# Two attentions with a PE row group per head and wider maxima, and a head mixing wholly on VectorE

## What was changed

In blocks 1 and 3 the query and key rows of every head are written by DMA to device memory as groups of 32 rows (block 1) or 64 (block 3): one row for the maximum, then the three high and low parts; a phase at the start fills the row of ones and the blank rows. The attention loads such groups, so that each head lies on rows of its own, and its matmuls name that row group. A maximum covers two banks (two heads), the exponentials one; the maxima are transposed over all 128 columns and subtracted from the queries in one operation over 128 rows. The loops are unrolled, and the mask is gone. Block 1 projects 64 key columns instead of 256. In head mixing all products move to VectorE, features lie outside heads in the buffers, the division comes after the sum, and GpSimd only adds the bias to X. The core of the diff, mostly the new lines:

```diff
+                    Qs, Ks, hd, blank, stacked = stack
+                    for n, piece in enumerate(blank):
+                        e.wait_ge(piece, 16)
+                    for n, (b, (dst, half, m)) in enumerate((b, x) for b in range(B) for x in tiles):
+                        e.wait_ge(fm_lo, n + 1)
+                        to, parts = (Qs, (0, 0, 1)) if dst is q else (Ks, (0, 1, 0))
+                        rows = rows_of(dst)
+                        heads = rows // hd
+                        for j, part in enumerate(parts):
+                            e.dma_start(to[b, heads * half:heads * (half + 1), 1 + hd * j:1 + hd * (j + 1), :],
+                                        dst[part][0:rows, at_of(dst, b, half), :].bitcast(F32)).then_inc(stacked[b], 16)
...
+    plan = []
+    for u in range(-2, NU + 1):
+        ahead = [("max", u + 1, i) for i in range(NM // 2, NM)] + [("max", u + 2, 0), ("turn", u, 0)] + \
+            [("max", u + 2, i) for i in range(1, NM // 2)]
+        plan += [x for x in ahead if x[0] == "turn" or 0 <= x[1] < NU]
+    number = {item: n for n, item in enumerate(plan)}
...
+            qt, g0 = divmod(2 * i, G)
+            out = claim(e, ("max", u, i))
+            for n, g in enumerate((g0, g0 + 1)):
+                rows = slice(R * g, R * g + KU)
+                e.matmul(out[:, n, :], QA[rows, u % 4, qt * P:(qt + 1) * P], KA[rows, u % 4, :],
+                         start=True, stop=True, tile_position=(R * g, 0)).then_inc(sm_ready, 1)
...
+            to = MX[:, u % 2, qt, :].rearrange("p (g r) -> p g r", g=G)[:, g0:g0 + 2, 0]
+            e.tensor_reduce(to, SM[:, number["max", u, i] % 2], AXX, ALU.max).then_inc(mx_done, 1)
...
+            out = claim(e, ("turn", u, 0))
+            if live(u + 1):
+                e.wait_ge(mx_done, (u + 2) * NM)
+                for qt in range(4):
+                    mm = e.transpose(out[:, 0, qt * P:(qt + 1) * P], MX[:, (u + 1) % 2, qt, :], core.ident[:])
+                mm.then_inc(mt_ready, 1)
+            if live(u - 1):
+                e.wait_ge(ot_done, u)
+                for qt in range(4):
+                    mm = e.transpose(out[:, 1, qt * P:(qt + 1) * P], OT[:, (u - 1) % 2, qt * P:(qt + 1) * P], core.ident[:])
+                mm.then_inc(to_ready, 1)
+
+        def dve_turn(e, u):
+            out = SM[:, number["turn", u, 0] % 2]
+            if live(u + 1):
+                e.wait_ge(mt_ready, u + 2)
+                e.tensor_tensor(QA[:, (u + 1) % 4, :], QA[:, (u + 1) % 4, :].bitcast(F32), out[:, 0, :],
+                                ALU.subtract).then_inc(m_done, 1)
...
+            n = u * n_st + 4 * s + a
+            need(e, exp_done, n - 2)
+            g, kt = part(a, s)
+            rows = slice(R * g, R * g + KU)
+            e.matmul(ST[:, n % 3, :], KA[rows, u % 4, kt * P:(kt + 1) * P], QA[rows, u % 4, :],
+                     start=True, stop=True, tile_position=(R * g, 0)).then_inc(st_ready, 1)
...
+            e.activation(PT[:, s % 2, a, :], ST[:, n % 3, :], ACT.Exp).then_inc(exp_done, 1)
...
+                    e.dma_start(QA[:, u % 4, :].bitcast(F32), Qs[b, G * h:G * h + G].rearrange("g r s -> (g r) s")
+                                ).then_inc(q_in[u % 4], 16)
+                    if shared:
+                        for g in range(G):
+                            e.dma_start(KA[R * g:R * g + R, u % 4, :].bitcast(F32), Ks[b, h]).then_inc(k_in[u % 4], 16)
+                    else:
+                        e.dma_start(KA[:, u % 4, :].bitcast(F32), Ks[b, G * h:G * h + G].rearrange("g r s -> (g r) s")
+                                    ).then_inc(k_in[u % 4], 16)
...
+                for u in range(-2, NU + 1):
+                    if G == 4:
+                        between = [[4], [5], [6], [7], [8], ["turn"], [9], [10, 11]]
+                    else:
+                        between = [[2], [3], [4], ["turn", 5]]
+                    for s in range(NS):
+                        for half in range(2):
+                            for a in (2 * half, 2 * half + 1):
+                                pe_scores(e, u, s, a)
+                            for x in between[2 * s + half]:
+                                if x == "turn":
+                                    pe_turn(e, u)
+                                else:
+                                    pe_max(e, u + 1 + x // NM, x % NM)
+                        pe_pv(e, u if s else u - 1, s - 1 if s else NS - 1)
...
-        def av_product(e, t, lo, hi):
-
-            shape = [P, hi - lo, HD, H]
-            a = SC[:, t % NB, lo:hi].unsqueeze(2).broadcast_to(shape)
-            v = VV[:, t % NB].rearrange("p (t d) -> p d t", t=H).unsqueeze(1).broadcast_to(shape)
-            out = AVP[:, t % 2].rearrange("p (h d t) -> p h d t", h=H, d=HD)[:, lo:hi]
-            return e.tensor_tensor(out, a, v, ALU.mult)
...
-                        av_product(e, t, 0, pool_heads(t)).then_inc(av_done, 1)
...
+                def rotate(t):
+                    e.wait_ge(rt_done, t + 1)
+                    need(e, prd_done, t - 1)
+                    tc = RT[:, t % 2, 0, :].rearrange("p (g r h) -> p r g h", r=2, h=H)
+                    ts = RT[:, t % 2, 1, :].rearrange("p (g r h) -> p r g h", r=2, h=H)
+                    r = RO[:, t % 2].rearrange("p (g r h) -> p r g h", r=2, h=H)
+                    e.tensor_tensor(r[:, 0], tc[:, 0], ts[:, 1], ALU.subtract)
+                    e.tensor_tensor(r[:, 1], ts[:, 0], tc[:, 1], ALU.add).then_inc(ro_done, 1)
+
+                def qk_products(t):
+                    e.wait_ge(ro_done, t + 1)
+                    need(e, sc_ready, t - 1)
+                    qv = RO[:, t % 2, 0:D].rearrange("p (d h) -> p d h", h=H).unsqueeze(3).broadcast_to([P, HD, H, H])
+                    kv = RO[:, t % 2, D:2 * D].rearrange("p (d t) -> p d t", t=H).unsqueeze(2).broadcast_to([P, HD, H, H])
+                    e.tensor_tensor(PRD[:, t % 2].rearrange("p d (h t) -> p d h t", h=H), qv, kv,
+                                    ALU.mult).then_inc(prd_done, 1)
+
+                def shift(t):
+                    s = t % 2
+                    sc = sc_ps[:, s, 0:H * H].rearrange("p (h t) -> p h t", h=H)
+                    e.wait_ge(sc_ready, t + 1)
+                    need(e, rc_done, t - 1)
+                    e.tensor_reduce(mx[:, s], sc, AXX, ALU.max).then_inc(mx_done, 1)
+                    e.wait_ge(mx_done, t + 1)
+                    need(e, av_done, t - (NB - 1))
+                    e.tensor_tensor(SC[:, t % NB], sc, mx[:, s].unsqueeze(2).broadcast_to([P, H, H]),
+                                    ALU.subtract).then_inc(sub_done, 1)
+
+                def sums(t):
+                    s = t % 2
+                    e.wait_ge(exp_done, t + 1)
+                    need(e, rc_done, t - 1)
+                    e.tensor_reduce(sm[:, s], SC[:, t % NB], AXX, ALU.add).then_inc(sm_done, 1)
+                    e.wait_ge(sm_done, t + 1)
+                    need(e, o_done, t - 1)
+                    e.reciprocal(rc[:, s], sm[:, s]).then_inc(rc_done, 1)
+
+                def av_products(t):
+                    e.wait_ge(v_done, t + 1)
+                    shape = [P, H, HD, H]
+                    a = SC[:, t % NB].unsqueeze(2).broadcast_to(shape)
+                    v = VV[:, t % NB].rearrange("p (d t) -> p d t", t=H).unsqueeze(1).broadcast_to(shape)
+                    need(e, av_summed, t)
+                    e.tensor_tensor(AVP[:].rearrange("p (h d t) -> p h d t", h=H, d=HD), a, v, ALU.mult).then_inc(av_done, 1)
+
+                def av_sums(t):
+                    e.wait_ge(av_done, t + 1)
+                    need(e, o_done, t)
+                    e.tensor_reduce(AVS[:], AVP[:].rearrange("p (h d t) -> p h d t", h=H, d=HD), AXX,
+                                    ALU.add).then_inc(av_summed, 1)
+
+                def divide(t):
+                    e.wait_ge(av_summed, t + 1)
+                    e.wait_ge(rc_done, t + 1)
+                    need(e, stored[t % 2], 16 * (t // 2))
+                    e.tensor_tensor(OO[:, t % 2].rearrange("p (h d) -> p h d", h=H), AVS[:],
+                                    rc[:, t % 2].unsqueeze(2).broadcast_to([P, H, HD]), ALU.mult).then_inc(o_done, 1)
+
+                for i in range(NT + 3):
                     if i < NT:
+                        rotate(i)
+                    if 0 <= i - 1 < NT:
+                        shift(i - 1)
+                    if i < NT:
+                        qk_products(i)
+                    if 0 <= i - 2 < NT:
+                        sums(i - 2)
+                        av_products(i - 2)
+                    if 0 <= i - 3 < NT:
+                        divide(i - 3)
+                    if 0 <= i - 2 < NT:
+                        av_sums(i - 2)
```

(186 more changed lines are left out.)

271 lines of the change are left out of this document (64 added, 207 removed).

## The program it belongs to

```python
# block 1: 32 query heads of 8 features; 8 key/value heads, each shared by 4 query heads
sim = jnp.einsum('bghnc,bhsc->bghns', q, k)      # q = x @ Wq / sqrt(32)
o = jnp.einsum('bghns,bhsc->bghnc', softmax(sim), v)
# block 3: 16 heads of 16 features
attn = softmax(jnp.einsum('gqd,gkd->gqk', q, k) / sqrt(16))
ctx = jnp.einsum('gqk,gkd->gqd', attn, v)
# block 4: per token, 16 heads attend to the 16 heads of the same token (after rope)
qk = jnp.einsum('bshd,bstd->bsht', q, k) / sqrt(16)
out = jnp.einsum('bsht,bstd->bshd', softmax(qk), v)
```

## Baseline

| engine | busy us | share of the span | instructions |
|---|---|---|---|
| TensorE, matmul (PE) | 1879.9 | 82% | 9294 |
| TensorE, weight load (PEld) | 1282.7 | 56% | 9294 |
| VectorE (DVE) | 1671.7 | 73% | 2860 |
| ScalarE (ACT) | 868.0 | 38% | 1593 |
| GpSimd (POOL) | 793.9 | 35% | 808 |

### Its profile

One profiled execution on the slowest core, in us unless ns is written; L12 is line 12 of the kernel. 1 busy time (PEld: TensorE's weight loads), 2 busy tenths in 40 slices (PEclk: granted clock), 3 DMA queues, 4 the chain that ended last, 5 costly groups with the idle time before them and its releaser, 6 DMA issues. The chain is left out here.

```text
span 2284.3 us, 30486 instructions
## 1 busy us (share of the span) xinstructions
PE 1879.9 (82%) x9294; PEld 1282.7 (56%) x9294; DVE 1671.7 (73%) x2860; ACT 868.0 (38%) x1593; POOL 793.9 (35%) x808
## 2 busy tenths in 40 slices
PE   7899999996979899899916899989988555307898
PEld 5455555554867766566505455557856444307786
DVE  3788888866656636666454899974469999986676
ACT  2366666654523322233212466653332121003321
POOL 0532323313121232100081433340258878755101
PEclk9799999997989989999958899999988776757899
DMA  2111111110000181212120222210000000011000
GB/s 91 42 29 34 28 28 34 28 56 17 1 8 1 43 351 51 76 61 61 47 69 10 63 54 52 54 40 17 1 6 3 5 14 17 5 23 65 5 15 19
DMA packets 86711, 92.70 MB, mean 41 GB/s; under 512 B 44865, under 2 KB 66881, under 8 KB 84674
## 3 DMA queue, kind: packets, MB, share of 16 engines
q1 hardware_dynamic: 82210, 78.44, 12.0%
q0 software_dynamic: 4384, 12.78, 1.7%
HBM read 45.22 MB, written 20.81 MB: 29 GB/s over the span
## 5 line engine op out<-in xcount | busy, mean ns | idle before, releaser
L527 DVE TENSOR_REDUCE l0a_MX_s<-l0a_SM 128x1 f32<-128x512 f32 x512 | 334.6, 688 | 45.1 <-PE l0a_SM L515 41.9
L566 ACT ACTIVATE l0a_PT<-l0a_ST 128x1024 f32<-128x1024 f32 x256 | 248.3, 1021 | 168.6 <-PE l0a_ST L555 168.6
L1691 POOL TENSOR_TENSOR l3a_AVP_s<-l3a_SC_s,l3a_VV_s 128x3840 f32<-128x3840 f32 (+1 forms) x16 | 217.9, 13622 | 73.0 <-DVE l3a_OO_s L1834 73.0
L678 POOL TENSOR_TENSOR l0a_KA_s<-l0a_KR,l0a_mask_s 128x512 fp32r<-128x512 f32 x128 | 129.1, 1039 | 313.3 <-DMA l0a_KR<-l_k_hi_s 302.8
L1739 PE MATMUL l3a_sc<-l3a_PRD_s,ident 128*128 128x256 f32 x512 | 138.4, 437 | 114.9 <-DVE l3a_PRD_s L1799 114.9
L515 PE MATMUL l0a_SM<-l0a_KA_s,l0a_QA 96*128 96x512 f32 x512 | 201.6, 440 | 11.0 <-POOL l0a_KA_s L678 11.0
L1739 PEld LDWEIGHTS l3a_sc<-l3a_PRD_s,ident 128*128 128x128 f32 x512 | 113.2, 224 | 137.0 <-DVE l3a_PRD_s L1799 117.9
L527 DVE TENSOR_REDUCE l2a_MX_s<-l2a_SM 128x1 f32<-128x512 f32 x256 | 166.9, 687 | 12.5 <-PE l2a_SM L515 7.4
L515 PEld LDWEIGHTS l0a_SM<-l0a_KA_s,l0a_QA 96*128 96x128 f32 x512 | 96.3, 193 | 138.7 <-DVE l0a_MX_s L527 89.0
L566 ACT ACTIVATE l2a_PT<-l2a_ST 128x1024 f32<-128x1024 f32 x128 | 127.4, 1022 | 95.2 <-PE l2a_ST L555 95.2
L555 PE MATMUL l0a_ST<-l0a_QA,l0a_KA_s 128*128 128x512 f32 x512 | 161.1, 397 | 0.0
(11 more groups left out here) (474 smaller groups left out, 4666.5 us busy)
## 6 DMA issues: line engine op xcount, KB each, us to landing
l1e_wall_s<-l_w SPq DMA_DIRECT2D x8, 1536.0 KB, 18.5
l_gathered<-l1e_zero_s SPq DMA_DIRECT2D x1, 4992.0 KB, 18.9
l1e_Xg_s<-l_gathered SPq DMA_DIRECT2D x39, 128.0 KB, 2.2
l_results<-l1e_Yb_s SPq DMA_DIRECT2D x39, 128.0 KB, 1.7
l0a_QA<-l_q_hi_s SPq DMA_DIRECT2D x64, 64.0 KB, 2.0
l0a_KR<-l_k_hi_s SPq DMA_DIRECT2D x64, 64.0 KB, 2.0
l2a_QA<-l2x_q_hi_s SPq DMA_DIRECT2D x64, 64.0 KB, 2.0
l2a_KR<-l2x_k_hi_s SPq DMA_DIRECT2D x64, 64.0 KB, 2.0
```

The lines of the kernel that those rows point to most:

```text
L527: e.tensor_reduce(MX[:, r % 2, qt, g:g + 1], SM[:, slot("max", cu, 4 * c + i), :], AXX, ALU.max).then_inc(mx_done, 1)
L566: e.activation(PT[:, s % 2, 2 * half:2 * half + 2, :], ST[:, 2 * half:2 * half + 2, :], ACT.Exp).then_inc(exp_done, 1)
L678: e.tensor_tensor(KA[:, r, g, :], KR[:, r % 2, :], mask[:, g:g + 1].broadcast_to([P, S]), ALU.mult).then_inc(ka_ready, 1)
L1691: return e.tensor_tensor(out, a, v, ALU.mult)
```

## Timing with the edit

Slower: a run takes 2.2% more time than it did.

The changed kernel takes 2334.05 us (median of 4 runs, 2325.05 to 2342.79) against 2284.06 us: 1.0219 times the time before, 95% interval 1.0177 to 1.0261. Slower, by 50 us; its profiled execution took 2330.79 us over a span of 2329.6 us, 45.3 us longer than before.

A forecast was written before the change was run, and what follows sets the result against it. It took TensorE and VectorE as both nearly full in the attentions, at nearly full clock, and VectorE as bounding head mixing. Savings of 38, 19, 8 and about 70 us sum to 135 us: 2150 us, range 2085 to 2215.

The forecast's parts named there:

- TensorE must get shorter for this to show: Both attentions: small-row matmul pairs on different row groups overlap at least partly, so VectorE's saving shows; 38 and 19 us.
- The way in which it would end slower: Attentions: small row groups halve TensorE's clock, units about 18 and 10 us, 2445 us in all; slower got 0.04.
- VectorE's sum of 11.0: First attention, per unit: eight two-bank reductions of 1.22 us, 9.8 us, with subtraction and division 11.0 instead of 12.2.
- the expected 38 us from the first attention: First attention: a unit falls from about 13.0 to 11.8 us, 32 x 1.2, 38 us saved.
- forecast were 19, from 7.5: Third attention: a unit falls from 7.5 to 6.9 us, 32 x 0.6, 19 us saved.
- the sum: Whole program: savings of both attentions, the smaller key projection and head mixing, 135 us, giving 2150 us.
- the smaller projection's gain: Block 1: the smaller key projection gives, by estimate, 8 us.
- Head mixing was right in kind and too small: Head mixing: all products on VectorE, a tile 16 to 17 us instead of 23.5; 16 x 4.5, about 70 us saved.

## Review

### Why the prediction was wrong

**The main cause: in the first attention, matmuls of 25 rows leave TensorE at half its clock for most of the time.** The granted clock fell from 0.98 to 0.65 there, units at 0.50 took 19.75 us instead of 13.1, and the stage grew by 127.9 us, from 433.8 to 561.7. When only the rows changed that the matmuls for its maxima and scores address (all 128, with the keys zero on the other heads' rows, in a larger buffer that is cleared ahead of the stage), the clock was 1.00 and the stage took 461.0 us; the program took 2246.5 us, 88 us under the changed kernel and 1.6% under the kernel before. With 64 rows it was 455.4 us for the stage and 2246.4 us for the program. So 101 to 106 of the 127.9 us go with the clock. With 25 rows on one group alone (one head computed in place of four), so that nothing overlapped and TensorE was busy 99.6% of the time, the clock stayed at 0.52 and the program took 2558.6 us. The padded rows add only zeros to the results, so more useful rows aren't needed; no run tells whether the other heads' queries, which are live on those rows, play a part, nor whether it is the 25 rows or the row group of 32. The Trainium skill, page "TensorE: Matmul & The Clock Gate", section "What's actually happening", says the gate follows "how busy the PE has been recently"; by the busy time that the profile shows, this case disagrees, with 99.6% busy at a clock of 0.52.

**The failed step: "TensorE must get shorter for this to show", by pairs on different row groups that overlap.** Pairs do overlap: three scores of 25 rows end within 0.51 us at full clock. The Trainium skill, page "TensorE: Matmul & The Clock Gate", section "Part 3: Packing small matmuls — row/col tiling", says that small matmuls on distinct row groups run at once, and the trace agrees with that. But the clock was taken as given from the kernel before: a stage that was to gain 38 us lost 127.9. The way in which it would end slower, half the clock with units of about 18 us, was named, and came true in the first attention (16.8 us on average, 13.5 to 19.8); "slower" got a chance of 0.04, and nothing of it went into the likeliest case. In the third attention, where that way put a unit at 10 us, the clock held after its first 15 us.

**Even at full clock a unit of the first attention isn't shorter.** 11.8 us was expected of 13.1, from VectorE's sum of 11.0. The two-bank maximum was sized right (1224 ns against 1.22 us). But the shortest unit after the first took 13.46 us, at a clock of 0.94, and with full clock throughout 13.82 us (128 rows) and 13.53 us (64 rows). In the changed kernel the fourth score of each step waits up to 0.45 us for a bank that ScalarE empties, one of three where there were four. With 128 rows nothing overlaps and TensorE's own row fills a step: eight matmuls from 304.78 us on, the product with the values from 306.86 to 307.86. That is read from the timelines; no run took the wait away. So the expected 38 us from the first attention weren't there in any case: at full clock, with 128 or 64 rows, the stage took 22 to 27 us more than before.

**The third attention was nearly right, in part by luck.** A unit takes 6.90 us, as forecast, instead of 7.4, and the stage is 13.0 us shorter; forecast were 19, from 7.5. In three runs that changed only the first attention (25 rows on one group, extra matmuls of one row, 64 rows) the same stage took 247.6 us, as long as before: the clock stayed at 0.50 for longer at its start, and four of the first units took 8.3 to 11.2 us before they settled at 6.90. Why it rose later there isn't shown. Left out of the sum was what feeds this attention: 48 writes to device memory at about 1.2 us of issue each, which end after the projection does. VectorE's first work in the attention waits 22.5 us behind them, and 23.3 us are lost. That is read from the timelines; no run took the writes away. In block 1 the writes and the fills at the start take back the smaller projection's gain: +10.5 and -4.6 us, where 8 us less were estimated.

**Head mixing was right in kind and too small.** A tile was to take 16 to 17 us, and takes 15.5; 104.6 us are saved instead of 70. From first to last output a tile takes 14.1 us on average instead of 19.0, 73 us over 15 tiles, near the forecast. The rest is the way in and out: the first output comes 66.3 us after the phase's first matmul instead of 93.5, probably since the pipeline is shorter and its first products need nothing of GpSimd, and 4 us come at the end. That VectorE was held up by GpSimd stands: a multiplication of 256 columns took 9.55 us beside GpSimd's and such operations take 0.42 us without it.

**Terms that were not in the sum.** The three attentions were to give 127 us and cost 10. All the rest was to give 8 us and cost 35: 10.5 at the start, 23.3 ahead of the third attention, and 7.1 ahead of head mixing, where two splits of the weights on VectorE took 9.3 us beside GpSimd's bias addition instead of 1.8, less 5.9 elsewhere.

### What to carry to other kernels

A matmul on a quarter of the array is worth its overlap only if the granted clock survives: look at the clock of the stage first, and compare with zero-padded rows before a layout is built on small groups; here padding the 25 rows to 64 gave the full clock. Before counting a faster TensorE, walk one step for the next wait, which was a score bank here. Rows assembled through device memory cost issue time on the queue wherever the phase's end waits for them: 48 writes held the next phase up by 23 us here.

### What was not expected of the hardware

Matmuls of 25 and of 128 rows in turn follow each other slowly. In a run with a matmul of 128 rows ahead of each 25-row score, each started 0.72 us after the one before it at half clock, where two of 25 rows on one group follow at about 0.43 us. In that run the clock was 0.52 to 0.59 although half of the score matmuls had 128 rows and TensorE showed 100% busy; why it was isn't settled. In the changed kernel the clock came back and fell again, over and over, through a stage of even work, so that single units of one kind range from 13.5 to 19.8 us. And 49 rows can be slow too: in the run with 64 rows in the first attention, the third had near its start a stretch of 20 us in which TensorE was busy throughout at a clock of 0.50, before it rose to 1.00.
